# One of 108 gathers of a block moved from GpSimd to ScalarE, as 128 one-pixel transfers

## The edit

Slot 17 of the last unit (g = 1, q = 2) of each block is no longer gathered by GpSimd. In phase 0 ScalarE waits for the block's second set of indices, has the 128 indices of that slot written into one row of SBUF, and then, in sixteen parts, loads 8 of them into registers and starts 8 transfers, each of two table rows (1 KB) for one pixel, into a tile of its own. The parts stand in four places: 4 parts ahead of `keep(n, 0, 0)`, 5 ahead of `keep(n, 0, 2)`, 5 ahead of `keep(n, 1, 0)` and 2 ahead of `keep(n, 1, 2)`. VectorE multiplies 17 slots of that unit in place, waits for the sixteen parts, and writes the product of the eighteenth into the corner buffer. ScalarE's loop over the two middle images is written out, so that each image names its own table.

```diff
+XSLOT = SLOTS - 1
+XPARTS = 16
+XLOADS = P // XPARTS
+XFIRST = 9
...
+        xcorn = spare[:, SLOTS * CG:SLOTS * CG + RUN]
...
+        irow = sb("irow", [P, P], I32)
...
+        def fetch_row(eng, n):
+
+            eng.wait_ge(s_idx[1], START + n + 1)
+            eng.sem_inc(s_gate, 1)
+            eng.dma_start(irow[0:1, :], idx[1][:, PT - 1, XSLOT:XSLOT + 1]
+                          ).then_inc(s_irow, 16)
+            eng.wait_ge(s_irow, START + 16 * (n + 1))
+            eng.sem_inc(s_gate, 1)
+
+        def fetch(eng, regs, b, parts):
+
+            for part in parts:
+                eng.reg_load(regs, irow[0:1, part * XLOADS:(part + 1) * XLOADS])
+                for p, reg in zip(range(part * XLOADS, (part + 1) * XLOADS), regs):
+                    row = eng.snap(reg, min_val=W, max_val=GROUPS * NPIX - 2)
+                    eng.dma_start(xcorn[p:p + 1, :], tables[b][ds(row, 2), :].rearrange("(o a) c -> o (a c)", o=1)
+                                  ).then_inc(s_xg[part], 16)
...
                                 for k in range(TAPS):
                                     t = SLOT[h][k]
+                                    if g and q == PT - 1 and t == XSLOT:
+                                        continue
                                     pool.indirect_dma_start(
...
                         normalise(xna, xa, held.coefs[:, 0, CT:2 * CT], held.coefs[:, 1, CT:2 * CT]).then_inc(s_xna, 1)
+                    if g == 0:
+                        fetch_row(act, n)
+                    fetch(act, regs, b, range(XFIRST, XFIRST + 5) if g else range(4))
                     act.wait_ge(s_halo[g], START + n)
                     keep(n, g, 0)
...
                         normalise(xn, xr, held.coefs[:, 0, 0:CT], held.coefs[:, 1, 0:CT]).then_inc(s_xn, 1)
+                    fetch(act, regs, b, range(XFIRST + 5, XPARTS) if g else range(4, XFIRST))
                     keep(n, g, 2)
...
+                if before:
+                    act.wait_ge(s_table, START + 16 * TSTORES * PHASES * b)
                 (every_phase if before else first_image)(act, phase)
...
-            every_image(act, image)
+            for b in range(B):
+                image(b, b < B - 1, b > 0)
...
-                v = corners[q].rearrange("p t (k c) -> p (t k) c", k=4)
-                dve.wait_ge(s_gat[g][q], GATHERED * (n + 1))
-                dve.tensor_tensor(v, v, bc(wt[g][:, q, :, :, :].rearrange("p t x y -> p (t x y)").unsqueeze(2),
-                                           [P, 4 * SLOTS, CG]), ALU.mult).then_inc(s_mix, 1)
+                by_gather = SLOTS - 1 if g and q == PT - 1 else SLOTS
+                v = corners[q][:, 0:by_gather, :].rearrange("p t (k c) -> p (t k) c", k=4)
+                weights = wt[g][:, q, :, :, :].rearrange("p t x y -> p t (x y)")
+                dve.wait_ge(s_gat[g][q], 16 * by_gather * (n + 1))
+                mix = dve.tensor_tensor(v, v, bc(weights[:, 0:by_gather, :].rearrange("p t k -> p (t k)").unsqueeze(2),
+                                                 [P, 4 * by_gather, CG]), ALU.mult)
+                if by_gather < SLOTS:
+                    for part in range(XPARTS):
+                        dve.wait_ge(s_xg[part], START + 16 * P // XPARTS * (n + 1))
+                    dve.sem_inc(s_gate, 1)
+                    mix = dve.tensor_tensor(corners[q][:, XSLOT, :].rearrange("p (k c) -> p k c", k=4),
+                                            xcorn.rearrange("p (k c) -> p k c", k=4),
+                                            bc(weights[:, XSLOT, :].unsqueeze(2), [P, 4, CG]), ALU.mult)
+                mix.then_inc(s_mix, 1)
```

More of the change, by code:

```diff
@@ L359, in phase_main @@
         s_rung = once("rung")
+        s_irow = sem("irow")
+        s_xg = [sem(f"xg{j}") for j in range(XPARTS)]
         s_x0 = sem("x0")
@@ L724, in _ @@
             act.activation(std[:, SECOND], var[:, SECOND], ACT.Sqrt, bias=held.eps[:, 0:1]).then_inc(s_std0, 1)
+            for k in range(SLOTS_PAIR):
+                act.wait_ge(s_pair_out[k], 16 * QUARTERS * QROWS // SLOTS_PAIR)
+            act.wait_ge(s_border, 16 * 3 * B)
             act.wait_ge(s_coef0, 2)
             act.wait_ge(s_lastw, 16 * len(LAST))
+            regs = [act.alloc_register(f"row{k}") for k in range(XLOADS)]
             def image(b, after, before):
```

## What the kernel has to compute

```python
def sample_with_offsets(x, offsets, k):          # per group, Cg = 64 channels
    loc = grid + kg + off                        # 9 taps per pixel
    x0 = floor(clip(loc_x)); y0 = floor(clip(loc_y)); x1 = x0 + 1; y1 = y0 + 1
    Ia = gather(y0, x0); Ib = gather(y1, x0); Ic = gather(y0, x1); Id = gather(y1, x1)
    return wa * Ia + wb * Ib + wc * Ic + wd * Id
def reference(x, ...):                           # x: (4, 96, 96, 256) float32
    x = x + conv0(group_norm(x))                 # 1x1, offsets, sampling, depthwise, 3x3
    x = x + conv1(group_norm(x))                 # in-projection, 4 taps, silu gate, out-projection
    return x
```

## Where the time went without the edit

| | before |
|---|---|
| median of 3 runs | 13672.88 us (13669.0 to 13675.45) |
| the profiled execution: its own time, its span | 13678.51 us, 13676.8 us |
| GpSimd busy | 9899.7 us (72%) |
| TensorE busy (matmul) | 9877.9 us (72%) |
| VectorE busy | 9865.5 us (72%) |
| ScalarE busy | 2455.8 us (18%) |
| granted TensorE clock, mean | 0.855 |

### Its profile

One profiled execution on the slowest core, in us unless ns is written; L12 is line 12 of the kernel. 1 busy time (PEld: TensorE's weight loads), 2 busy tenths in 40 slices (PEclk: granted clock), 3 DMA queues, 4 the chain that ended last, 5 costly groups with the idle time before them and its releaser, 6 DMA issues. The chain is left out here.

```text
span 13676.8 us, 156799 instructions
## 1 busy us (share of the span) xinstructions
PE 9877.9 (72%) x53635; PEld 5842.4 (43%) x53635; DVE 9865.5 (72%) x8962; ACT 2455.8 (18%) x5377; POOL 9899.7 (72%) x10419
## 2 busy tenths in 40 slices
PE   5666666666777777777777777777777676767779
PEld 3333333333444444444444444444444444444447
DVE  6666666666777777777777777777777777777765
ACT  2111111111111111111111111111111111111124
POOL 5777777777777777777777777777777777777740
PEclk8888888878888888888888888888888888888889
DMA  6444444444444444444444444444433333333321
GB/s 208 137 139 137 139 139 140 139 134 131 132 133 131 133 131 133 131 133 131 130 131 133 131 133 131 133 130 135 130 122 119 121 119 121 119 121 119 122 79 44
DMA packets 1048590, 1761.23 MB, mean 129 GB/s; under 512 B 425040, under 2 KB 687536, under 8 KB 1048368
## 3 DMA queue, kind: packets, MB, share of 16 engines
q0 software_dynamic: 500352, 1369.06, 32.6%
q1 hardware_dynamic: 466480, 324.39, 8.2%
q10 hardware_dynamic: 81664, 66.54, 1.5%
HBM read 1569.15 MB, written 190.05 MB: 129 GB/s over the span
## 5 line engine op out<-in xcount | busy, mean ns | idle before, releaser
L610 POOL DMA_INDIRECT b_room<-table,b_idx x10368 | 9855.2, 951 | 3198.4 <-issue 3182.9
L856 PE MATMUL b_pcv<-b_room,held_wf 128*64 128x380 f32 (+1 forms) x28416 | 4503.2, 478 | 0.0
L1142 DVE TENSOR_TENSOR b_room<-b_room,b_pwt 128x4608 f32<-128x4608 f32 x576 | 2852.3, 4952 | 1442.6 <-DMA b_room<-table,b_idx 1369.6
L856 PEld LDWEIGHTS b_pcv<-b_room,held_wf 128*64 128x64 f32 x28416 | 2000.5, 137 | 2478.3 <-issue 2477.5
L1147 DVE TENSOR_REDUCE b_samp<-b_room 128x1152 f32<-128x4608 f32 x288 | 2344.7, 8141 | 35.5
L1147 DVE TENSOR_REDUCE b_spare<-b_room 128x1152 f32<-128x4608 f32 x288 | 2338.9, 8121 | 35.8
L631 ACT ACTIVATE b_room<-b_ptr 128x384 f32<-128x384 f32 x1728 | 809.8, 490 | 8426.0 <-PE b_ptr L840 8382.8
L840 PE MATMUL b_ptr<-held_ident,b_samp 128*128 128x128 f32 x2592 | 502.4, 335 | 1888.2 <-DVE b_samp L1147 1816.3
L840 PE MATMUL b_ptr<-held_ident,b_spare 128*128 128x128 f32 x2592 | 525.0, 347 | 1740.8 <-DVE b_spare L1147 1696.4
L840 PEld LDWEIGHTS b_ptr<-held_ident,b_samp 128*128 128x128 f32 x2592 | 346.3, 168 | 2069.2 <-issue 1877.4
L850 PE MATMUL b_pcv<-b_room,held_wf 128*128 128x380 f32 (+2 forms) x3552 | 1205.4, 495 | 18.5 <-issue 13.8
(11 more groups left out here) (136 smaller groups left out, 5860.4 us busy)
## 6 DMA issues: line engine op xcount, KB each, us to landing
b_room<-table,b_idx POOLq DMA_INDIRECT x10368
b_ywin<-y_t SPq DMA_DIRECT2D x96, 576.0 KB, 5.2
table<-b_yp SPq DMA_DIRECT2D x576, 96.0 KB, 2.8
b_side<-x_t SPq DMA_DIRECT2D x281, 192.0 KB, 3.8
b_xres<-x_t SPq DMA_DIRECT2D x192, 192.0 KB
x_t<-b_x SPq DMA_DIRECT2D x192, 192.0 KB, 2.0
b_xx<-x_t SPq DMA_DIRECT2D x144, 192.0 KB
y_t<-b_ych ACTq DMA_DIRECT2D x144, 192.0 KB, 2.9
```

The costliest lines, as they stand in the source:

```text
L610: pool.indirect_dma_start(out=corners[q][:, t, :], out_offset=None, in_=rows, in_offset=bass.IndirectOffsetOnAxis(ap=idx[g][:, q, t:t + 1] ...
L856: mm = pe.matmul(dst[h * CG:(h + 1) * CG, :, cols], held.wf[:, g, 4 * h + j, 3 * dy + dx, :], src, start=False, stop=a == len(order) - 1 a ...
L1142: dve.tensor_tensor(v, v, bc(wt[g][:, q, :, :, :].rearrange("p t x y -> p (t x y)").unsqueeze(2), [P, 4 * SLOTS, CG]), ALU.mult).then_inc( ...
```

## Timing with the edit

Slower: a run takes 4.5% more time than it did.

The changed kernel takes 14290.94 us (median of 4 runs, 14287.81 to 14293.24), the kernel before 13672.45 us beside it: a ratio of 1.0451, 95% interval 1.0438 to 1.0465. It is 618 us slower. Its profiled execution has a span of 14286.1 us, 609.3 more than before.

The account below looks back on a forecast made before the run. GpSimd's gathers were taken to bound the two middle images; delays of 13.3 us a block less 7.6 us of waits for gathers gave some 5.7 us, 270 us in 48 blocks: 13,673 + 270, about 13,940 us, range 13,550 to 14,700.

Parts of the forecast that it names:

- GpSimd paced the kernel, and a gather is worth 1.26 us a block: GpSimd in the middle images: its gathers set the pace; one fewer saves 1.26 us a block, 121 us over 96 blocks.
- A pixel costs 0.60 us of ScalarE's issue: ScalarE's one-pixel transfers: 0.60 us of issue each, an estimate with bounds 0.42 to 0.70, for 128 pixels a block.
- The condition for a gain: Case for faster (0.38): at 0.45 us a pixel or less every fetch fits, GpSimd stays the limit, 13,552 us.
- The 40 pixels come 5 us late: Ahead of keep(n,0,2): 40 pixels take 24 us of ScalarE's issue where 19 are free, 5 too many.
- the 19 us in which ScalarE was free: ScalarE before keep(n,0,2): free from 6166.4 to 6185.5, 19 us, as room for the 40 pixels.
- a reserve of 7.6 us a block: VectorE in the kernel before: 7.6 us a block of waiting for gathers, set against 13.3 us of delays.
- The last 16 pixels hold VectorE for 8 us: Second phase's last unit: 16 pixels take 9.6 us, land 2.9 us later, so VectorE waits 8 us after its product.
- The middle images end 5.7 us a block slower, 270 us: Middle images: the round through VectorE, ScalarE and TensorE becomes the limit, some 5.7 us a block over, 270 us in 48 blocks.
- The outer images break even: First and last images: the change roughly breaks even there, adding nothing to the forecast.

## Afterwards

### Why the prediction of 13,940 us had the right sign and was too small

The main cause: ScalarE issues transfers in two places where the others wait for it or for the data, and the two delays add up on one round of VectorE, TensorE and ScalarE, which became longer than GpSimd's pace. Leaving out the 40 pixels ahead of the first phase's last copy out of PSUM took 636 us off the changed kernel (14290.9 to 13654.9 us). Leaving out the last 16 pixels, ahead of the second phase's last copy, took 541 us off (13749.6 us). With only the other 72 left it ran in 13580.0 us, 28 us over a kernel without any fetch (13552.0 us). Each removal alone nearly reaches GpSimd's pace, so the two savings overlap: together with the rest they are 739 us.

- **GpSimd paced the kernel, and a gather is worth 1.26 us a block.** Right. Without the fetch the kernel took 13552.0 us, what 96 x 1.26 us gives within 2 us, and every image ran at 133.8 us a block.
- **A pixel costs 0.60 us of ScalarE's issue.** Too high. 40 pixels took 21.05 us in the trace, 0.53 each with the register loads. This error alone would have made the forecast too slow, not too fast. The condition for a gain, 0.45 us a pixel or less so that every fetch fits, was not met. Nor would it have been enough for that: by the prediction's own rows the last 16 pixels would then take 7.2 us and land 2.9 us later, where VectorE's product lasts 5 us, and 40 pixels would take 18 us, where the 12 us of the next point were free.
- **The 40 pixels come 5 us late.** This step failed: they came about 9 us late. It took the 19 us in which ScalarE was free as a fixed stretch. But 7.0 of them were VectorE's wait for that unit's gathers, as the kernel before shows at its product:

```profile
6171.35 4.95 DVE L1142 TENSOR_TENSOR b_room<-b_room,b_pwt 128x4608 f32<-128x4608 f32 x1 [6.97 <-DMA b_room<-table,b_idx]
```

The same waits for gathers were then set a second time against all delays, as a reserve of 7.6 us a block. Once VectorE falls behind GpSimd that wait is gone. In the changed kernel the product has no idle time before it:

```profile
7261.76 4.94 DVE L1185 TENSOR_TENSOR b_room<-b_room,b_pwt 128x4608 f32<-128x4608 f32 x1
```

The unit was then summed 10.9 us after ScalarE's last activation (7274.8 - 7263.9). With these 40 pixels left out, ScalarE was free there for 12.0 us, while with them the copy started after 21.3 us, 9.3 us late. TensorE idled 9.24 us for the copy, and leaving these pixels out gave 10.0 us a middle block back (145.0 to 135.0).

- **The last 16 pixels hold VectorE for 8 us.** Right. It idled 6.6 us in the block looked at, and leaving them out gave 8.3 us a middle block back (145.0 to 136.7).
- **The middle images end 5.7 us a block slower, 270 us.** Mis-sized by the 40 pixels' term: 9.9 us a block, 454 us. The reserve of 7.6 us was about right. In neither of the two runs with one removal did VectorE wait for gathers in the middle images, so neither saving was cut short by GpSimd's pace. The terms close: 10.0 + 8.3 us of delay against a round of some 126.7 us without them (145.0 - 18.3, an estimate that takes the two as additive) make 145.0, where the kernel before needed 135.1. The kernel before gives nearly the same round, 127.5 us (135.1 less its 7.6 us of waits for gathers).
- **The outer images break even.** Wrong, and put in without a sum of its own. Over 23 blocks each, the first gained 46.9 us and the last lost 107.5 us (139.9 against 135.2 us a block). VectorE had more waiting for gathers there to use up in the kernel before: 15.2 us a block in the last image (316.1 us over 20.8 blocks) and 27.9 in the first (599.1 over 21.5). The last image's is less than the 18.3 us of delay that the middle images show. How long each delay is in the outer images was not taken apart.
- **Image starts were not in the sum.** They cost 96 us. There no convolution stands ahead of the first copy, and the first 32 pixels, which fit elsewhere, hold it back as well: in the third image's first block the timeline of ScalarE has

```profile
6948.58 16.23 ACTq L399 DMA_DIRECT2D b_spare<-table  x32
6964.92 0.87 ACT L660 ACTIVATE b_room<-b_ptr 128x384 f32<-128x384 f32 x2 [19.57 <-issue]
```

With the 72 pixels alone the four first blocks cost 25 us more than with none. The rest of the 96 was not taken apart.

Of the 341 us that the forecast of 270 us lacked against the 611 us of the traces, 184 lie in the middle images, 96 in the first blocks and 61 in the rest of the outer images.

The row that looked like the answer was not: VectorE's 668.5 us for the pixel transfers nearly equal the loss. With the 40 early pixels left out that wait still came to 496.8 us, and the time was the one before the change. The larger cost has no row of its own, as ScalarE's issue isn't counted as busy; it shows as "issue" ahead of the copy (425.4 us in 20 blocks, 21 each) and as TensorE's wait for that copy (205.1 us, 9 to 10 a block).

The Trainium skill says on its page "Trainium Kernel Development and Optimization", under Key Constraints, that transfers issued from the SP, ACT and POOL queues share the same 16 DMA engines, so that issuing from several engines saves the sequencer's issue time only. The runs are in line with the last part: the move saved 1.24 us of GpSimd's time a block and cost about 65 us of ScalarE's issue (16.0 + 21.1 + 20.4 + 7.9 in the block looked at), while the gathers kept their 950 ns with and without the pixel transfers. On which DMA engines the transfers ran was not looked at.

### What to carry to other kernels

An idle stretch ahead of a wait is not free time of a fixed length: ask what ends the wait, and whether the change takes that away. Here 7 of the 19 us hung on the very gathers that the change was to overtake, and the same slack can't be spent twice. When work moves to an engine that is 18% busy, ask for each place whether the next instruction on that engine is one that others wait for, and add up the delays that lie on one round; each alone may nearly fit, and both together cost 4.5%.

### What the runs showed of the hardware

A one-pixel transfer is cheaper to issue than a large one, but takes longer than its rows add up to. The changed kernel's lines of ScalarE's queue (ns min/median/max):

```profile
L396 ACTq TENSOR_LOAD <-b_irow x1536: 718/826/2119, 179.9 to 13786.4; - x192
...
L398 ACTq FUSED_REGOPS  x12288: 44/44/60, 180.7 to 13790.3; - x199
...
L399 ACTq MOVE b_spare<-table x12288: 29/29/42, 180.8 to 13790.3; - x199
L399 ACTq DMA_DIRECT2D b_spare<-table x12288: 222/234/524, 180.9 to 13790.4; - x199
```

234 ns stand against 427 ns for a 192 KB store on the same queue in the same run (384 ns in the kernel before). With 29 and 44 ns of register work and an eighth of the 826 ns of a load of eight registers the rows come to 0.41 us a pixel; 40 in a row took 0.53 each (21.05 us). The 0.12 us by which the two differ have no row. The Trainium skill's page "DMA: Bandwidth & Descriptors" gives in its section Latency and other measured facts a floor of about 600 ns for a `tensor_load`; the trace agrees, as none of the loads that it timed took under 718 ns, for eight registers at once.
